# The second up product of an expert unit in two PSUM banks in turn, with changed orders on VectorE and GpSimd and in the last step

## The edit

`w3_bank` puts the second up product of slot n in psB for even n and in psC for odd n, and the shared unit's product goes by the same rule. `freed` names the semaphore by which TensorE knows that the bank's reader of two slots before is done; before, it waited for the slot before. In the last step the shared unit comes first in both halves. On VectorE the second statistics of X and their aggregate move from slots 8 and 9, ahead of the multiplication into hid, to slot 9 behind it; one piece of the split of the MLP's input moves behind the expert's multiplication of slot 5; the statistics of h (`p_stats`) move from slots 17 and 18 to the end of the iteration; in the first iteration `m_h` moves from slot 17 to slots 9 and 11. On GpSimd `p_hb` moves ahead in the first iteration.

```diff
@@ helpers @@
-            if c == LAST and n >= ALLU:
-                return 1, (n - ALLU - 1) % ALLU
+            if c == LAST:
+                return n // ALLU, (n % ALLU - 1) % ALLU
             return n // ALLU, n % ALLU
         def position(c, q, uu):
-            return uu if q == 0 else ALLU + uu + (c == LAST)
+            return ALLU * q + uu + (c == LAST)
+        def expert_ahead(c, n):
+            count = 2 * ALLU * c + n
+            while unit(*(divmod(count - 1, 2 * ALLU)))[1] == UNITS:
+                count -= 1
+            return count
+        def late(q, uu):
+            return q == 0 and uu < LATE
         def down_units(c, n):
             if c == LAST and n < MLP_SLOT:
-                return {4: (0, 1), 5: (2, 3)}.get(n, ())
+                return {2: (0,), 4: (1,), 5: (2, 3)}.get(n, ())
...
-        def shared_bank(c, q):
-            return psR[:, q, :] if c == LAST else psC[:, :]
+        def w3_bank(n):
+            return psC if n % 2 else psB
+        def freed(c, n):
+            count = 2 * ALLU * c + n - 1
+            return (gu_ready, LATE * c + unit(c, n - 2)[1] + 1) if n >= 2 and late(*unit(c, n - 2)) else (hid_ready, count)
@@ TensorE, a_f1_pair @@
                     if c is not None and j == 1:
-                        pe.wait_ge(hid_ready, 2 * ALLU * c + MLP_SLOT)
+                        pe.wait_ge(hid_ready, 2 * ALLU * c + MLP_SLOT - 1)
@@ TensorE, c_up @@
                 if uu == UNITS:
-                    if c != LAST:
-                        pe.wait_ge(hid_ready, 2 * ALLU * c + n)
-                    product(shared_bank(c, q), w1_h[:, uu, :], w1_l[:, uu, :], h2_h[:, q, :], h2_l[:, q, :]).then_inc(w1_ps, 1)
+                    pe.wait_ge(*freed(c, n))
+                    product(w3_bank(n)[:, :], w1_h[:, uu, :], w1_l[:, uu, :], h2_h[:, q, :], h2_l[:, q, :]).then_inc(w1_ps, 1)
                     return
...
-                    pe.wait_ge(silu_done, 2 * ALLU * c + n - (uu == 0) - (uu == 0 and n == ALLU + 1))
+                    pe.wait_ge(silu_done, expert_ahead(c, n))
...
-                if not first and q == 0 and 1 <= uu <= LATE:
-                    pe.wait_ge(gu_ready, LATE * c + uu)
-                elif not first:
-                    pe.wait_ge(hid_ready, 2 * ALLU * c + n - (uu == 0) - (uu == 0 and n == ALLU + 1))
+                if not first:
+                    pe.wait_ge(*freed(c, n))
...
-                product(psB[:, :], w3_h[:, uu, :], w3_l[:, uu, :], h2_h[:, q, :], h2_l[:, q, :]).then_inc(w3_ps, 1)
+                product(w3_bank(n)[:, :], w3_h[:, uu, :], w3_l[:, uu, :], h2_h[:, q, :], h2_l[:, q, :]).then_inc(w3_ps, 1)
@@ GpSimd, iteration, slot 6 @@
                             pool.wait_ge(s_wlo, len(SPLITS))
+                            p_hb(s, p, 0)
+                            p_hb(s, p, 1)
                             inv_std("h", 1)
...
                         if c is None:
-                            p_hb(s, p, 0)
-                            p_hb(s, p, 1)
                             inv_std("x", m)
@@ VectorE, iteration @@
-                    if c is not None and n == LATE:
-                        c_hidden(c, 1)
-                        c_hidden(c, 2)
+                    if c is not None and n == (LATE if c != LAST else LATE + 1):
+                        c_hidden(c, n - 2)
+                        c_hidden(c, n - 1)
                     if c is not None and 1 <= n < 2 * ALLU:
                         c_gu(c, n)
-                    if s is not None and n == 8:
-                        a_stats3(s, 1)
-                    if s is not None and n == 9:
-                        aggregate("X", s)
...
                     if s is not None and n == 5:
                         a_u2hi(s, 0)
-                        a_u2lo(s, 0)
-                    if c is not None and LATE <= n < 2 * ALLU:
+                    if c is not None and (LATE if c != LAST else LATE + 1) <= n < 2 * ALLU:
                         c_hidden(c, n)
                     for link in links:
                         a_route(s, link)
+                    if s is not None and n == 9:
+                        a_stats3(s, 1)
+                        aggregate("X", s)
...
                     if s is not None and n == 5:
+                        a_u2lo(s, 0)
                         a_u2hi(s, 1)
                         a_u2lo(s, 1)
...
                     if c is None and n == 9:
                         m_u(m, (1,))
+                        m_h(m, 0)
...
                         p_v(p, 1)
+                        m_h(m, 1)
...
-                    if c is None and n == 17:
-                        m_h(m, 0)
-                        m_h(m, 1)
-                    if m is not None and n == 17:
-                        p_stats(m, 0)
...
-                    if m is not None and n == 18:
-                        p_stats(m, 1)
                 if p is not None:
                     a_mask(p, 1)
+                if m is not None:
+                    p_stats(m, 0)
+                    p_stats(m, 1)
                 if c is not None:
                     c_out(c, 1)
```

More of the change, by code:

```diff
@@ L780, in c_silu @@
                 act.wait_ge(w1_ps, 2 * ALLU * c + n + 1)
-                if 2 <= n < LATE + 2:
-                    act.wait_ge(gu_ready, LATE * c + n - 1)
+                back = unit(c, n - 2) if n >= 2 else (1, UNITS)
+                if late(*back):
+                    act.wait_ge(gu_ready, LATE * c + back[1] + 1)
                 elif c or n >= 2:
@@ L787, in c_silu @@
                 else:
-                    act.activation(g[F:P, n % 2, :], shared_bank(c, q)[0:F, :], ACT.Silu).then_inc(silu_done, 1)
+                    act.activation(g[F:P, n % 2, :], w3_bank(n)[0:F, :], ACT.Silu).then_inc(silu_done, 1)
             def c_y(c, q):
@@ L1207, in c_gu @@
                     dst = hid_of(c, n)
-                    dve.tensor_tensor(dst[F:P, :], shared_bank(c, q)[F:P, :], g[F:P, n % 2, :], ALU.mult).then_inc(hid_ready, 1)
+                    dve.tensor_tensor(dst[F:P, :], w3_bank(n)[F:P, :], g[F:P, n % 2, :], ALU.mult).then_inc(hid_ready, 1)
                     return
@@ L1211, in c_gu @@
                     dve.wait_ge(hid_ready, 2 * ALLU * c + n - LATE + 1)
-                if n < LATE:
+                if late(q, uu):
                     dve.wait_ge(w3_ps, 2 * UNITS * c + uu + 1)
-                    dve.tensor_tensor(gu[:, n % LATE, :], psB[:, :], g[:, n % 2, :], ALU.mult).then_inc(gu_ready, 1)
+                    dve.tensor_tensor(gu[:, n % LATE, :], w3_bank(n)[:, :], g[:, n % 2, :], ALU.mult).then_inc(gu_ready, 1)
                 else:
@@ L1222, in c_hidden @@
                     return
-                if n < LATE:
-                    dve.wait_ge(gu_ready, LATE * c + n + 1)
+                if late(q, uu):
+                    dve.wait_ge(gu_ready, LATE * c + uu + 1)
                     ring_wait(c, q, uu)
@@ L1229, in c_hidden @@
                 dve.wait_ge(w3_ps, 2 * UNITS * c + UNITS * q + uu + 1)
-                dve.tensor_tensor(hid_of(c, n), psB[:, :], gu[:, n % LATE, :], ALU.mult).then_inc(hid_ready, 1)
+                dve.tensor_tensor(hid_of(c, n), w3_bank(n)[:, :], gu[:, n % LATE, :], ALU.mult).then_inc(hid_ready, 1)
             def c_out(c, q):
@@ L1387, in iteration @@
                             m_u(p)
-                    if c is not None and n == LATE - 1:
-                        c_hidden(c, 0)
+                    if c is not None and n == (LATE - 1 if c != LAST else LATE):
+                        c_hidden(c, n - LATE + 1)
                     if c is None and n == MLP_SLOT:
```

## What the kernel has to compute

```python
h = layernorm(x) * (1 + ca) + sa
x = x + ga * attn_block(h)      # linear attention, then x + f2(gelu(f1(layernorm(x))))
h = layernorm(x) * (1 + cb) + sb
scores = sigmoid(h @ gate_w.T)  # the best 2 of 4 groups, then the best 4 experts
comb = weights of the 4 chosen experts, 0 for the others      # (T, 16)
h1 = einsum('td,eid->tei', h, w1)        # first up product
h3 = einsum('td,eid->tei', h, w3)        # second up product
y = einsum('tei,edi,te->td', silu(h1) * h3, w2, comb)
z = (silu(h @ ws1.T) * (h @ ws3.T)) @ ws2.T                   # shared expert
x = x + gb * (y + z)
```

## Baseline

| | |
|---|---|
| median of 3 runs | 661.54 us (658.73 to 663.38) |
| the profiled execution's own time | 663.57 us |
| span of the profiled execution | 661.6 us |
| mean granted TensorE clock | 0.951 |
| TensorE (PE) busy | 611.7 us, 92% of the span |
| its weight loads (PEld) busy | 396.0 us, 60% |
| VectorE (DVE) busy | 482.1 us, 73% |
| ScalarE (ACT) busy | 289.3 us, 44% |
| GpSimd (POOL) busy | 164.5 us, 25% |
| chain of waits, by engine | PE 74%, DVE 12%, issue 4%, POOL 3%, ACT 3% |

### Profiler output for the unedited kernel

How to read it: one execution, slowest core, us unless ns; L and a number is a source line. 1 busy time by engine, 2 the same in 40 slices (tenths; PEclk the granted TensorE clock), 3 DMA queues, 4 the chain that set the end, 5 groups by cost and what they waited for, 6 DMA issues and landing times.

```text
span 661.6 us, 8705 instructions
## 1 busy us (share of the span) xinstructions
PE 611.7 (92%) x2624; PEld 396.0 (60%) x2624; DVE 482.1 (73%) x1635; ACT 289.3 (44%) x499; POOL 164.5 (25%) x202
## 2 busy tenths in 40 slices
PE   6769779999999999999999999999999998999897
PEld 4445646665665766666665666566665665665454
DVE  6889778688885878677885778778855778167554
ACT  4504634642465444642454444643455422542231
POOL 2444423410253023410244013410260104010000
PEclk9758769999999999989999899999999998999899
DMA  7210044000641037000730028110630027000631
GB/s 224 55 30 2 33 143 132 24 25 21 196 139 32 17 105 217 33 16 19 217 120 32 17 69 231 41 32 17 203 104 32 17 74 220 20 26 21 206 96 33
DMA packets 51135, 54.46 MB, mean 82 GB/s; under 512 B 6352, under 2 KB 32912, under 8 KB 51088
## 3 DMA queue, kind: packets, MB, share of 16 engines
q1 hardware_dynamic: 51088, 53.90, 26.8%
HBM read 44.96 MB, written 4.72 MB: 75 GB/s over the span
## 4 chain that ended last, share of the span: by engine, by line
PE 74%; DVE 12%; issue 4%; POOL 3%; ACT 3%; DMA 1%; SPq 1%; POOLq 0%; DVEq 0%; ACTq 0%
PE psCY L568 17%; PE psAB L369 10%; PE psAB L371 9%; PE psAB L370 8%; PE psR L507 7%; PE psR L469 3%; PE psR L523 2%; DVE hid L1230 2%; PE psR L398 2%; PE psR L474 2%; PE psR L465 2%; PE psP L412 2%; PE psP L448 2%; PE psP L420 2%; DVE x L1086 1%
## 5 line engine op out<-in xcount | busy, mean ns | idle before, releaser
L568 PE MATMUL psCY<-hid,w 128*128 128x512 f32 (+1 forms) x288 | 148.3, 608 | 0.8 <-DVE hid L1226 0.8
L786 ACT ACTIVATE g<-psAB 128x512 f32<-128x512 f32 x128 | 76.1, 594 | 159.5 <-PE psAB L371 151.8
L369 PE MATMUL psAB<-h_h,w_h 128*128 128x512 f32 x256 | 134.4, 525 | 12.2 <-DVE hid L1230 11.4
L1217 DVE TENSOR_TENSOR gu<-g,cbuf 128x512 f32<-128x512 f32 x104 | 71.2, 685 | 89.0 <-ACT g L786 88.2
L371 PE MATMUL psAB<-h_l,w_h 128*128 128x512 f32 x256 | 103.3, 403 | 0.0
L370 PE MATMUL psAB<-h_h,w_l 128*128 128x512 f32 x256 | 102.8, 401 | 0.0
L369 PEld LDWEIGHTS psAB<-h_h,w_h 128*128 128x128 f32 x256 | 49.0, 192 | 54.2 <-DVE hid L1230 23.9
L1230 DVE TENSOR_TENSOR hid<-psAB,gu 128x512 f32<-128x512 f32 x104 | 71.7, 689 | 8.3 <-DVE gu L1217 3.6
L507 PE MATMUL psR<-gf,f 128*128 128x512 f32 x128 | 64.0, 591 | 0.0
L568 PEld LDWEIGHTS psCY<-hid,w 128*128 128x128 f32 (+1 forms) x288 | 50.7, 192 | 22.1 <-issue 13.3
L745 ACT ACTIVATE gf<-psAB,f1bias 128x512 f32<-128x512 f32 x64 | 43.1, 686 | 39.9 <-PE psAB L371 33.2
(11 more groups left out here) (222 smaller groups left out, 1071.2 us busy)
## 6 DMA issues: line engine op xcount, KB each, us to landing
cbuf<-comb_rows SPq DMA_DIRECT2D x256, 128.0 KB, 3.0
xa<-in_x SPq DMA_DIRECT2D x16, 256.0 KB, 3.9
xb<-in_x SPq DMA_DIRECT2D x16, 256.0 KB, 4.9
Xo<-X SPq DMA_DIRECT2D x8, 512.0 KB, 3.9
out<-o SPq DMA_DIRECT2D x16, 256.0 KB, 2.3
X<-in_w1T SPq DMA_DIRECT2D x1, 512.0 KB, 5.5
Xo<-in_w3T SPq DMA_DIRECT2D x1, 512.0 KB, 6.4
w<-in_w2T SPq DMA_DIRECT2D x1, 512.0 KB, 6.6
```

What stands on the lines that cost most here:

```text
L369: pe.matmul(out, w_h, x_h, start=start, stop=False)
L568: pe.matmul(psY[:, :], w2[rows, uu, :], hid[rows, (2 * ALLU * c + n) % HIDS, :], start=(n % ALLU == 0), stop=(n % ALLU == ALLU - 1)).then_ ...
L786: act.activation(g[:, n % 2, :], psA[:, :], ACT.Silu).then_inc(silu_done, 1)
L1217: dve.tensor_tensor(gu[:, n % LATE, :], g[:, n % 2, :], cbuf[:, (UNITS * q + uu) % RING, :], ALU.mult).then_inc(gc_ready, 1)
```

## Expected

The prediction took TensorE to bound the kernel, busy for 92% of the span. Its terms, 17 - 5 - 2 + 1 = 11 us gained, gave 650 us, 8 in 10 between 639 and 662.

## On the chip

New time over old: 1.0035, so close to no change.

The changed kernel takes 663.09 us (median of 21 runs, 661.12 to 666.23) against 660.98 us before in runs beside it: a ratio of 1.0035, with a 95% interval of 1.0022 to 1.0048. It is slower by a third of a per cent. The profiled execution took 666.23 us, its span is 664.2 us and the mean granted clock of TensorE 0.956, so this trace is of a run at the slow end.

The account below looks back on a forecast made before the run.

Parts of the forecast that it names:

- The gain from the second bank: Before each second up product: TensorE's 11.4 us of pauses and half of 12.5 us of weight-load waits go, about 17 us.
- The later statistics of X: VectorE's aggregate moves back 0.69 us; TensorE waits that much at the following transposes in seven steps, 5 us lost.
- The later statistics of h: They delay ScalarE, which already waits 23.7 us in seven steps for them; 2 us charged.
- The first step's orders: Reordering in the first step, taken as worth 1 us gained.
- The last step's new order: Shared unit first also relieves the 2.83 us pause at 620 us, at the start of the last step.
- The strongest way to the other side: Wait for h's statistics doubles, first silu holds TensorE throughout: 24 us lost against 13 gained, 672 us; over 1% slower 0.08.

## Looking back

### Why the prediction was wrong

The forecast was 650 us, from 17 us gained by the second bank, 5 and 2 us lost by the later statistics of X and of h, and 1 us gained in the first step; the kernel took 663.09 us. What failed is the size of the terms: the runs show about 12 us gained by the bank, 16.2 us lost by the two later statistics and 2.3 us gained by the remaining orders. The main cause of the outcome is that two reorderings on VectorE, made along with the second bank, each put a chain of normalisation on TensorE's path, and together they took back more than the bank gave. The bank alone, with every other order as before, takes the kernel from 661.23 to 649.14 us (12 us faster); with the other moves but both statistics in their old places it takes 646.89 us; with the statistics moved it takes 663.09 us.

**The gain from the second bank, put at about 17 us.** The forecast counted all of TensorE's 11.4 us of pauses for the bank and half of the 12.5 us more that its weight loads waited. The mechanism was right: no wait of the second up product's matmuls for their bank is left. The size was too large: 12 us were gained, and not as counted. In a steady step of the kernel before, the pause of 1.22 us and the gap around it cost 1.4 us, but with both statistics in their old places that part of the step is only 0.2 us shorter without it. TensorE reaches the transposes of X earlier and finds X not normalised yet. Before, ScalarE's half of un, the normalised X, ended at 216.41 us, and TensorE began its eight transposes, which took 1.03 us, at 216.55 us; the last four of them, which read that half, had thus some 0.6 us to spare, less than the pause. The pause covered another chain: without it, TensorE stops 0.36 and 0.31 us at the transposes, and from the last matmul ahead of them to the first behind them takes 2.39 us in place of 1.11 us. The gain came from elsewhere: 0.5 us a step where the second up product's weight loads had waited for hid (0.9 us before, 0.2 us after, between the gate's matmul and the transpose of comb), 5.2 us in the last step, where a pause of 2.83 us and a stretch of low clock behind it had been, and two stretches of low clock in the five steady steps that no longer came, about 1.5 us each. The Trainium skill, on the page "Perfetto Trace Analysis" under "Optimization Strategy", says that consistent bubbles on the engine that should be saturated can mean too little SBUF or PSUM for the next tile; this case agrees that a further bank removes them (8.6 us of such waits between 80 and 600 us, then none), and adds that their sum is not yet the gain.

**The later statistics of X, charged 0.69 us in seven steps, 5 us.** This is the term that was mis-sized most. The forecast took only the aggregate's delay, and let TensorE wait for no more than that. Putting these statistics back in the changed kernel alone gains 10.5 us. The moved aggregate ends 0.85 us later in the step and not 0.69; then the first GpSimd operation behind it takes 0.56 us in place of 0.20 and the last 0.30 in place of 0.20, so that the shift comes 1.31 us later (27.62 us after the step's MLP begins, 26.31 before). TensorE's stops, 0.36 and 0.31 us with the old order, grow to 1.56 and 0.32 us, which costs 1.2 us in each of seven steps, 8.4 us; and in some steps the matmuls behind that stop ran at a lower clock, which cost 1.6 us more in the one measured (33.96 against 32.35 us for the same part of a step).

**The later statistics of h, charged 2 us.** They cost 4.8 us: putting them back alone brings the kernel from 663.09 to 658.31 us. The chain was named rightly (statistics of h, GpSimd, ScalarE's normalisation, then silu), but what of it reaches TensorE was not worked out. ScalarE's wait grew by 1.20 us, from 2.33 to 3.53 us, in the step looked at, and silu stands behind it in ScalarE's order. Before, that silu ended at 244.25 us and the matmul behind it began at 244.42 us, 0.17 us to spare; so TensorE, which had waited nothing there, stopped for 1.0 us in each of five steps.

**The first step's orders, put at 1 us.** With them the start of the kernel, up to the second step's MLP, took 110.57 us in place of 113.23 us, 2.7 us less in one trace of each, and the medians differ by 2.3 us. The last step's new order, which was expected to help against the pause of 2.83 us, showed no gain beside the bank.

**The strongest way to the other side,** that the wait for the statistics of h doubles and TensorE is held for all of it, named one of the two chains but not the dearer one: ScalarE's wait grew by half, and TensorE was held for 5 of the 24 us. What the sum lacked is the same in all three terms: for each moved piece, how long its reader could still wait. That slack was about 0.6 us for un, against a chain made 1.31 us later and a TensorE come 1.5 us earlier, and 0.17 us for silu, against a chain made 1.20 us later; both could be read from the trace of the kernel before, by setting the end of the last operation of the chain beside the start of the matmul that reads it.

What stays open is how much of each loss is the lower clock. Runs of the changed kernel differ in it (granted 0.954 to 0.969), and no run isolated it. The traces give a size: between the first 100 us and the last matmul the stretches at the lower clock number four in the kernel before, four in the changed kernel, two with the statistics of X back, four with those of h back, and one each with both back and with the bank alone. At about 1.5 us each, an estimate from the stretches in steady steps, that is some 4 to 5 us between the profiled executions of the changed kernel and of the one with both statistics back, which lie 19.7 us apart.

### What to carry to other kernels

Before counting a pause of the busiest engine as gain, go to the next instruction in its order that reads from another chain, and compare the time at which that operand is ready with the time at which the engine would now come: the gain is at most the pause, and at most what that operand had to spare (here 0.2 us came of a pause of 1.2 and a spare time of 0.6 us). A piece of work moved back on an engine with idle time is not free if something small and serial hangs behind it (here statistics, three GpSimd operations, a normalisation): move it only by the slack of its last reader. Where a change bundles a new buffer with new orders, time the buffer alone first.

### What the runs showed of the hardware

GpSimd's operation ve_X, of 128x8 values, took 0.56 us in place of 0.20 us in seven of the eight steps of the changed kernel, where it ran beside a VectorE multiplication whose two inputs both lie in SBUF (gu from g and cbuf, 211.40 to 212.06 us). Beside a multiplication that reads PSUM and SBUF (hid from psCY and gu, 207.77 us on, with both statistics put back) it took 0.20 us. The Trainium skill, on the page "GPSIMD Engine Reference" under "Key points", says that GpSimd shares its SBUF interfaces with VectorE and meets contention with VectorE instructions that have two SBUF inputs; the trace agrees, at 0.36 us: of the 48 ve_X in the six traces the 14 beside that multiplication took 0.56 us, the other 34 took 0.20 to 0.22 us. GpSimd's spans in a profile are rough, and what the operation did in the 0.36 us no trace shows.

Stops of TensorE of 1.0 to 1.6 us, and one of 2.83 us, were followed in some steps, and not in others, by a stretch at the lower of its two levels, 1.2 GHz in place of 2.4. Windows of the kernel before, around the pause at 287.09 us and behind it (columns: window, us, busy us of TensorE, its weight loads, VectorE, ScalarE and GpSimd, granted clock, DMA share, GB/s):

```profile
286.00:288.90 2.90, 1.81 (x5) 0.78 (x5) 2.36 (x9) 0.66 (x2) 2.17 (x4) 1.00 0.00 0
288.90:292.90 4.00, 4.00 (x15) 3.22 (x15) 2.34 (x7) 2.83 (x7) 0.00 (x0) 0.57 0.00 0
```

The granted clock is 0.57 over the 4 us behind the pause, and this part of the step took 1.5 us more than the same part of the step before it. With both statistics put back, where no stop in a steady step is over 0.4 us, none of the five steps shows such a stretch, and the mean granted clock of the kernel is 0.971. Between the first 100 us and TensorE's last matmul the six traces have sixteen such stretches and 38 stops of TensorE of 1.0 to 2.8 us; each stretch comes soon after one of these stops, and 22 of the stops were followed by none.
